# A graph-attention layer: lists loaded on SyncE's queue, the node table awaited by GpSimd alone, fewer chunks per group at the end, and the last block in two passes

### What is the reference?

```
h     = relu(layernorm(x))                       # (6250, 256)
z     = h @ W.T
logit = (z[src] @ a_src) + (z[dst] @ a_dst) + edge_attr @ a_e
e     = leaky_relu(logit, 0.2)
ex    = exp(e - segment_max(e, dst)[dst])
alpha = ex / segment_sum(ex, dst)[dst]
out   = x + segment_sum(alpha[:, None] * z[src], dst)
```

### What was edited?

In the prologue the lists `src` and `dst` are loaded by SyncE, between the loads of x, rather than by ScalarE's queue; the padded copy of `dst` in DRAM is gone (the blocks read `dst` itself, with padding set in SBUF for the first and last block). GpSimd takes three of ten rows per stage instead of two, and converts the line and the lists at other points; VectorE prepares stages two ahead, and several of its operands lie in PSUM. The first two blocks' gather indices are made in the prologue. SyncE no longer waits for the table; GpSimd does, after all engines have gone into the sorted path.

In the sorted path two small copies per block (`id_now`, `d3_now`) go from VectorE to ScalarE, and ScalarE copies `dst_wide` to PSUM, from where `fall` takes one operand. The last groups have fewer chunks (new drift limits, with tests in the prologue), and block 48 runs in two passes: the first nine chunks, then the rest; its edge terms are made a block earlier.

```diff
+DRIFT_AT_END = ((44, 46, 4), (46, 48, 3), (48, 49, 2))
-    NP, ON_PE, ON_POOL = 2, 4, 2
+    NP, ON_PE, ON_POOL = 2, 4, 3
...
                     load(0)
-                    load(1)
-                    sp.wait_ge(weights_in, 48)
-                    for k in range(2, NS):
-                        load(k)
                     (line's three loads)
+                    load(1)
+                    sp.wait_ge(weights_in, 48)
+                    load(2)
+                    for s, ends in ((0, src_rows), (1, dst_rows)):
+                        for p, n in ((0, RB_P), (RB_P, RB - RB_P)):
+                            sp.dma_start(listed[p:p + n, s], ends[p:p + n]).then_inc(rows_in[s], 16)
+                    for k in range(3, NS):
+                        load(k)
-                    sp.dma_start(tenth(dst_pad[FRONT:FRONT + E]), tenth(dst)).then_inc(pads_out, 16)
...
-                    sp.wait_ge(table_out, 32 * NS)
...
-                    for s in range(2):
-                        pool.wait_ge(rows_in[s], 32)
-                        nc.gpsimd.tensor_copy(rows_f[:, s], listed[:, s]).then_inc(rows_cast[s], 1)
...
+                    pool.wait_ge(uv_bc_kept, 1)
+                    dots(0)
+                    cast(0)
+                    dots(1)
+                    cast(1)
                     for k in range(2, NS):
                         dots(k)
...
                     act.wait_ge(ones_made, 1)
+                    nc.scalar.activation(warm[:], ones[:, 0:1], ACT.Sqrt).then_inc(warmed, 1)
...
                 def body():
                     pool.sem_inc(slot_free, 1)
+                    pool.wait_ge(table_out, 32 * NS)
                     steps(pool, one)
...
+    HEAD, HEAD_PARTS = 9, 2
+        if kb == -1 and b < G + 1 - drift.get(w.c, SHARED):
+            return False
+        if kb == 1 and b > drift.get(w.c + 1, SHARED):
+            return False
...
+                        nc.scalar.copy(steps_ps, dst_wide[:, 1 - h]).then_inc(steps_kept, 1)
...
-                    nc.vector.tensor_tensor(fall[:], dst_wide[:, h, 0:WIDE - 1], dst_wide[:, h, 1:WIDE],
+                    left = steps_ps[:, 0:WIDE - 1] if in_psum else dst_wide[:, h, 0:WIDE - 1]
+                    nc.vector.tensor_tensor(fall[:], left, dst_wide[:, h, 1:WIDE],
...
-                    if has(k, 1, NB):
+                    if has(k, 1, NB) and not is_last(k.plus(1)):
                         edge_terms(k.plus(1))
+                    if is_last(k.plus(2)):
+                        edge_terms(k.plus(2))
...
+                    d_side = z_ps[0:PN, :]
+                    nc.vector.tensor_copy(d_side, uv_bc[:, 1, :]).then_inc(d_side_kept, 1)
-                        nc.vector.tensor_tensor_reduce(product[:, n % 2, :], hs[:, t, 0:F], uv_bc[:, 1, :], 1.0, 0.0,
+                        nc.vector.tensor_tensor_reduce(product[:, n % 2, :], hs[:, t, 0:F], d_side, 1.0, 0.0,
```

More of the change, by code:

```diff
@@ L85, in gnn_kernel @@
     assert G * (NW - 1) < NC - 1 and NC <= G * NB - 1
[L86 to L90, removed]
+    WIDE = CH + 2 * HALO
+    FIRST = 5
     RB = (NC - 1) // 10
@@ L123, in gnn_kernel @@
         uv_bc = sb("uv_bc", [PN, 2, F], F32)
+        index = sb("index", [FULL, UNROLL, G], I32)
+        dst_wide = sb("dst_wide", [G, 2, WIDE], I32)
+        gathered = [sem(f"gathered{s}") for s in range(UNROLL)]
         rows = sb("gathered_rows", [FULL, UNROLL, G, ROW], F32)
@@ L128, in gnn_kernel @@
         assert (UNROLL - 1) * G >= TN
-        late_d = [NT * k + j for k in range(NS) for j in range(ON_PE, NT)]
+        wide_set = sem("wide_set")
+        table_out = sem("table_out")
+        late_d = [NT * k + j for k in range(NS) for j in (*range(ON_POOL), *range(ON_POOL + ON_PE, NT))]
         with ExitStack() as ctx:
@@ L180, in gnn_kernel @@
             src_kept = sem("src_kept", ctx)
-            chain = sem("chain", ctx)
+            sums_linked = sem("sums_linked", ctx)
+            roots_linked = sem("roots_linked", ctx)
+            index_made = sem("index_made", ctx)
             pool_product = sem("pool_product", ctx)
@@ L356, in turn @@
                     def turn(k, q):
[L358 removed]
+                        wait(pe, h_made, k.times(NT, ON_POOL + 2 * q + 2))
                         for t in range(2):
@@ L380, in _, with turn_rows @@
                     pe.wait_ge(uv_kept, 1)
[L382 to L391, removed]
+                    def turn_rows(s, q, into):
+                        pe.wait_ge(rows_cast[s], 1)
+                        for b in range(5):
+                            mm = nc.tensor.transpose(into[0:CH, RB * b:RB * b + RB],
+                                                     rows_f[:, s, 5 * q + b, :], ident[0:RB, 0:RB])
+                        mm.then_inc(src_turned if s == 0 else dst_turned, 1)
                     def one(k):
@@ L435, in one @@
                     def one(k):
-                        for j in range(2, 8):
+                        for j in range(2, NT):
                             relu(k, j)
-                            if j in (3, 5):
-                                move(k, (j - 3) // 2)
-                            if j == 7 and k.c + 1 < NS:
+                            if j in (ON_POOL + 3, ON_POOL + 5):
+                                move(k, (j - ON_POOL - 3) // 2)
+                            if j == 3 and k.c == 0:
                                 root(k.plus(1))
-                        relu(k, 8)
-                        relu(k, 9)
+                        if k.c + 2 < NS:
+                            root(k.plus(2))
                         if k.c + 1 < NS:
@@ L462, in _, with keep_src @@
                     act.sem_inc(dots_free, 1)
-                    steps(act, one)
-                    for q in range(2):
-                        act.wait_ge(rows_turned, q + 1)
+                    def keep_src(q):
+                        act.wait_ge(src_turned, q + 1)
                         nc.scalar.copy(src_all[:, 5 * RB * q:5 * RB * (q + 1)],
-                                       turned_rows[q][0:CH, 0:5 * RB]).then_inc(src_kept, 1)
+                                       turned_rows[0][0:CH, 0:5 * RB]).then_inc(src_kept, 1)
+                    for k in range(NS):
+                        if k == 3:
+                            keep_src(0)
+                            act.wait_ge(src_kept, 1)
+                            for n in range(2):
+                                nc.scalar.copy(index[:, n, :], src_all[:, G * n:G * n + G]).then_inc(index_made, 1)
+                        one(Step(k))
+                    keep_src(1)
                 @block.vector
                 def _(dve):
-                    links = 9
                     def dot(k, j):
@@ L504, in edges @@
                         rel = rel_all[:].rearrange("p (k g) -> p k g", g=G)
[L505 to L509, removed]
+                        narrow = [test for k0, k1, drift in DRIFT_AT_END for test in (
+                            (rel[:, k0:k1, drift + 1], ALU.min, -1, 0),
+                            (rel[:, k0 - 1:k1 - 1, G - drift], ALU.max, 1, 1 - WN))]
@@ L510, in edges @@
+                        tests = ((rel[:, 1:NB, 0], ALU.min, -1, -WN), (rel[:, 0:NW, SHARED + 1], ALU.min, -1, 0),
+                                 (rel[:, 0:NW, G - SHARED], ALU.max, 1, 1 - WN), (rel[:, 0:NW, G - 1], ALU.max, 1, 1 - 2 * WN),
+                                 (rise[:, 0], ALU.min, -1, 0), (rise[:, 1], ALU.min, -1, 1), *narrow)
+                        for n, (what, op, m, a) in enumerate(tests):
+                            at = PN if n in (4, 5) else CH
                             nc.vector.tensor_reduce(low[0:at, n:n + 1], what, AX.X, op).then_inc(lows, 1)
-                        dve.wait_ge(lows, 6)
@@ L518, in normal, with spread @@
-                    def normal(k, dots_of=None):
-                        def between(n):
-                            if dots_of is not None and n < ON_DVE:
-                                dot(dots_of, n)
+                        dve.wait_ge(lows, 2 * TESTS)
+                        nc.vector.tensor_reduce(bad[:, TESTS:TESTS + 1], bad[:, 0:TESTS], AX.X, ALU.max).then_inc(bads, 3)
+                    def spread(k):
                         h = k.c % 2
+                        total = nt[f"sum{h}"]
@@ new lines, in spread @@
+                        mean_e, sq_e = (stats[:, :, m] for m in (1, 2))
+                        mean_o, sq_o = (odd[:, :, m] for m in range(2))
+                        nc.vector.tensor_tensor(nt["gap"], mean_e, mean_o, ALU.subtract).then_inc(sums_linked, 1)
+                        nc.vector.tensor_tensor(total, mean_e, mean_o, ALU.add).then_inc(sums_linked, 1)
+                        nc.vector.tensor_tensor(nt["sq"], sq_e, sq_o, ALU.add).then_inc(sums_linked, 1)
+                        wait(dve, sums_linked, k.times(6, 2))
@@ L588, in _ @@
                     nc.vector.tensor_copy(uv_bc[:], uv_bc_ps[0:PN]).then_inc(uv_bc_kept, 1)
```

(106 more changed lines are left out.)

274 lines of the change are left out of this document (139 added, 135 removed).

### What does the profiler show before the change?

How to read it: one execution, slowest core, us unless ns; L and a number is a source line. 1 busy time by engine, 2 the same in 40 slices (tenths; PEclk the granted TensorE clock), 3 DMA queues, 4 the chain that set the end, 5 groups by cost and what they waited for, 6 DMA issues and landing times.

```text
span 1148.8 us, 16837 instructions
## 1 busy us (share of the span) xinstructions
PE 894.5 (78%) x4885; PEld 720.3 (63%) x4885; DVE 823.8 (72%) x2629; ACT 461.1 (40%) x575; POOL 821.4 (72%) x897
## 2 busy tenths in 40 slices
PE   4603788887888788788788788788888788788886
PEld 3602666666666666676667576666666567666665
DVE  6864577677686777686786786786776786876864
ACT  5635253353353443343443443433533533533500
POOL 1757777777777777777777777777777777777760
PEclk9556888988989989988989898889889898898898
DMA  9576555755656656656656556557556556566540
GB/s 251 182 222 190 151 155 158 199 155 160 195 154 175 182 154 180 177 154 175 180 156 194 159 153 190 167 159 196 156 160 195 154 160 196 153 170 188 151 110 17
DMA packets 174533, 193.43 MB, mean 168 GB/s; under 512 B 124212, under 2 KB 139634, under 8 KB 173873
## 3 DMA queue, kind: packets, MB, share of 16 engines
q0 software_dynamic: 39888, 109.82, 34.5%
q1 hardware_dynamic: 131938, 82.16, 25.1%
q10 hardware_dynamic: 2682, 1.15, 0.5%
HBM read 179.97 MB, written 13.52 MB: 168 GB/s over the span
## 4 chain that ended last, share of the span: by engine, by line
POOL 54%; issue 20%; PE 9%; DVE 9%; ACT 1%; DMA 0%; POOLq 0%; DVEq 0%; ACTq 0%
POOL gathered_rows L854 54%; PE acc L895 8%; DVE wts L1060 7%; PE z_ps L928 1%; DVE ef_a L1040 1%; DMA gathered_rows<-node_table,index 0%; PE aggT_ps L920 0%; ACT agg L996 0%; PE turn_bank L912 0%; DVE o L1120 0%; DVE fall L1036 0%; ACT ex L1003 0%; DVE leaky L1105 0%; DVE below L1108 0%; DVE both L1102 0%
## 5 line engine op out<-in xcount | busy, mean ns | idle before, releaser
L854 POOL DMA_INDIRECT gathered_rows<-node_table,index x831 | 790.6, 951 | 261.2 <-issue 252.5
L895 PE MATMUL acc<-gathered_rows,wts 128*128 128x257 f32 x2814 | 747.2, 423 | 139.9 <-DVE wts L1060 127.1
L895 PEld LDWEIGHTS acc<-gathered_rows,wts 128*128 128x128 f32 x2814 | 584.2, 214 | 257.6 <-DVE wts L1060 138.3
L1060 DVE TENSOR_SCALAR wts<-held_ps,rel,ex 128x128 f32<-128x128 f32 x1407 | 452.8, 399 | 14.0 <-ACT ex L1003 13.4
L981 ACT ACTIVATE apart<-dst_bc,id_now 128x2176 bf16<-128x2176 int16 x147 | 184.1, 1315 | 8.6 <-DMA dst_wide<-dst_pad 8.1
L986 ACT ACTIVATE is_dst<-apart,one_col 128x2176 bf16<-128x2176 bf16 x147 | 184.2, 1315 | 2.1
L1003 ACT ACTIVATE ex<-below 128x17 f32<-128x17 f32 x49 | 10.7, 218 | 330.0 <-DVE below L1108 326.3
L996 ACT ACTIVATE agg<-acc,den 128x256 f32<-128x256 f32 x49 | 23.2, 473 | 272.9 <-DVE den L1070 272.9
L1083 DVE TENSOR_TENSOR r<-gathered_rows,ee 128x17 f32<-128x17 f32 x49 | 9.0, 184 | 129.2 <-DMA gathered_rows<-node_table,index 129.0
L1092 DVE TENSOR_TENSOR_SCAN fwd<-cut,turn_bank 17x191 f32<-17x191 f32 x49 | 26.4, 539 | 73.3 <-PE turn_bank L912 73.3
L1040 DVE TENSOR_TENSOR ef_a<-ef,held_ps 128x1088 f32<-128x1088 f32 x49 | 62.1, 1268 | 0.0
(11 more groups left out here) (119 smaller groups left out, 419.4 us busy)
## 6 DMA issues: line engine op xcount, KB each, us to landing
dst_bc<-dst_pad SPq DMA_DIRECT2D x49, 544.0 KB
ef<-in_edge_attr SPq DMA_DIRECT2D x48, 544.0 KB
gathered_rows<-node_table,index POOLq DMA_INDIRECT x831
x_now<-in_x SPq DMA_DIRECT2D x48, 128.0 KB, 5.4
out<-o SPq DMA_DIRECT2D x48, 128.0 KB, 2.0
node_table<-gathered_rows SPq DMA_DIRECT2D x5, 1128.8 KB
x_all<-in_x SPq DMA_DIRECT2D x10, 560.0 KB
dst_wide<-dst_pad SPq DMA_DIRECT2D x49, 17.0 KB
```

The source lines that it names most:

```text
L854: pool.indirect_dma_start(out=rows[:, s, j, :], **on_row(table, index[:, s, j:j + 1])).then_inc(gathered[s], 16)
L895: mm = nc.tensor.matmul(acc[:, w.c % 2, 0:F + 1], wts[:, n, :], rows[0:CH, chunk // G % UNROLL, chunk % G, 0:F + 1], start=(n == first), s ...
L1060: ins = nc.vector.tensor_scalar(wts[:, n, :], iota_ps[:, at:at + WN], rel[:, h, b:b + 1], ex[:, h, b:b + 1], ALU.is_equal, ALU.mult)
```

### What were the times without the change?

| what | value |
|---|---|
| time, median of 3 | 1151.79 us (1149.98 to 1151.8) |
| the profiled execution | 1150.6 us, span 1148.8 us |
| mean granted TensorE clock | 0.871 of full speed |
| busy: TensorE, VectorE, ScalarE, GpSimd | 78%, 72%, 40%, 72% of the span |
| chain that ended last | GpSimd 54%, issue 20%, TensorE 9%, VectorE 9%, ScalarE 1% |

### What was expected?

The prediction took one chain as the bound: prologue, 831 back-to-back gathers on GpSimd at about 1.25 us each, and the work behind the last. 1151.8 - 11 - 3 - 12 = 1126 us, range 1117 to 1136.

### What happened to the run time?

Faster: a run takes 1.3% less time than it did.

The changed kernel takes 1137.66 us (median of four, 1136.54 to 1139.27) against 1151.8 us: a ratio of 0.9865, 95% interval 0.9848 to 0.9883, some 14 us faster. The forecast was 1126 us, with a range of 1117 to 1136; the gain is a little over half of the 26 us that were summed up.

The account below looks back on a forecast made before the run.

Parts of the forecast that it names:

- the 26 us that were summed up: Whole kernel: 11 us before the gathers, 3 us in them and 12 us behind them, taken from 1151.8 us.
- the middle term: In the 831 gathers: operands moved to PSUM and copies moved to ScalarE save about 3 us.
- both outer terms: Before the first gather 11 us less, and behind the last gather 12 us less.
- Behind the last gather: From the last r to the end: 31.5 us fall to some 19 us, 12 us less.
- I count some 19 us: From the last r to the end, with nine chunks treated ahead, edge terms earlier and fewer chunks; 31.5 us before.
- Before the first gather: Prologue: 7 us from the dots and 4 us from the hand-over, 11 us less in all.
- 7 us from the dots: Prologue: GpSimd no longer stands 14.67 us for the dst list, but its dots grow to three rows; 7 us gained.
- 4 us for the hand-over: Last dot to first gather, 8.36 us before: only the table's landing stays between them; 4 us gained.
- In the gathers: Mean gather 951 ns where most rows show 945; some of that goes, about 3 us over 831 gathers.
- The strongest way to the other side: Block loop: ScalarE's added copies lengthen every block by over 3.2 us, giving some 1155 us; chance of slower 0.03.
- VectorE's 2.6 us of slack: Per block: VectorE waits some 2.6 us for gathers, 129 us in all, so savings inside a block gain nothing by themselves.

### Why the forecast had the direction right and the size wrong

The main cause of the measured outcome: the kernel won about 4 us in each of three stretches (4.1 us before the first gather, 3.7 us in the gathers, 3.5 us behind the last one, by the traces), where 11, 3 and 12 were forecast. (They add up to 11.3 us; the medians differ by 14.1 us, since the changed kernel's profiled execution was the longest of its four.) Before the first gather the table's last store came to hang on ScalarE, which is done at 59.02 us where it was done at 59.53; behind the last gather VectorE comes to the last chunks 13.4 us after the last gather's start, where a kernel that waits for them comes after some 4 us. The direction, the bound (831 gathers back to back at 1.25 us), and the middle term were right; both outer terms were sized as if only the engine that was looked at set them.

**Behind the last gather: forecast 12 us, got 3.5 us by the traces and 4 to 5 us by undoing it.** The forecast let the last r (VectorE's first operation on a block's gathered rows) start when the gathers land, as before. The step that failed is "I count some 19 us" from there to the end. The count itself was right: from the last r to the end are 18.6 us. But that r starts 13.4 us behind the last gather's start (11.2 to 12.6 us in four other runs with two passes), where a single pass starts it 3.7 to 4.0 us behind, when its data are there. VectorE has block 47's 23 weights (7.4 us) and the whole first pass of block 48 (10.3 us from its r to the second one) to do first, and block 47 itself reaches its weights only at 1100.5 us. With one pass and the fewer chunks kept, the last r came 3.7 us behind the last gather's start and 27.8 us before the end, together 31.5 us, against 29.9 to 32.0 us in the five traces with two passes. In the traces the fewer chunks make most of the gain (32.1 us from the last r to the end with the whole end put back, 27.8 us with fewer chunks in one pass), and the two passes mostly shift work. In time it looks the other way: the run with one pass was 0.25% above the changed kernel and 0.33% above a run with two passes and the edge terms, like it, in their old place (ratios 0.989, 0.9865 and 0.9857, intervals overlapping), so the two passes may be worth 3 to 4 us. How the end's 4 to 5 us divide stays open; that they are not 12 does not.

Making block 48's edge terms (those that need no gathered row) a block earlier, which was counted as a gain, stands in VectorE's order in front of window 45's denominator. TensorE then stands idle for 5.17 us, and its next ten matmuls run slowly. TensorE's timeline in the changed kernel:

```profile
1091.08 0.69 PE L965 MATMUL turned_bank<-ident,agg 128*128 128x128 f32 x2 [5.17 <-ACT agg L1077]
1091.56 4.40 PE L936 MATMUL acc<-gathered_rows,wts 128*128 128x257 f32 x10
...
1096.98 2.33 PE L936 MATMUL acc<-gathered_rows,wts 128*128 128x257 f32 x10
```

Busy time by window (its length, then TensorE, its weight loads, VectorE, ScalarE, GpSimd; then the granted clock, the DMA share and GB/s), same kernel: 0.53 is nearly the lower level of 1.2 GHz, 1.00 is 2.4 GHz.

```profile
1091.00:1096.00 5.00, 4.92 (x13) 4.04 (x14) 0.09 (x2) 0.39 (x2) 3.78 (x5) 0.53 0.39 105
1096.00:1101.00 5.00, 4.24 (x45) 3.37 (x43) 2.32 (x8) 0.22 (x1) 3.78 (x5) 1.00 0.41 110
```

With the edge terms put back, TensorE stood idle for 2.08 us, and the ten matmuls were slow even so (3.93 us, granted clock 0.67 from 1086 to 1091 us): what the early terms cost is idle time, and at most a small part of the slow matmuls. Block 47's weights came 4.2 us earlier against the last gather and the end was 2.1 us shorter in the trace, but the time (0.9857 against 0.9865) did not move beyond its interval. It is a small part of the miss at most.

**Before the first gather: forecast 11 us, got 4.1.** Two steps failed. "7 us from the dots": GpSimd's last dot ended 4.6 us earlier (57.95 instead of 62.51 us), since GpSimd now waits for ScalarE's relu in each of its last four stages (3.98, 1.94, 2.45 and 1.70 us). "4 us for the hand-over": nothing; from the last dot to the first gather it was 8.36 us and is 8.78. The forecast let GpSimd's dots release the table, as they did before. After the change TensorE's dots do: ScalarE has copied them at 59.02 us, 1.1 us behind GpSimd, and only then can the last store go, which takes 6.4 us to land; the first gather follows 0.95 us later. Before, the last store's issue (63.55 us) and the sorted path's first instruction (68.83 us) were 5.3 us apart, landing and block's end together, and the index copies and the rest took 2.0 us more. So the change saved some 1 us of those 2.0, and a longer landing and ScalarE's lateness took it back. And ScalarE is no quicker through its five stages: from its first relu to that copy it took 43.0 us before (16.58 to 59.53) and takes 44.1 us now (14.89 to 59.02). It starts 1.7 us earlier and no longer stands 2.8 us while TensorE turns the lists, but now it waits for variances that VectorE has to make two stages ahead, and for TensorE's dots. Waits in the first 70 us of the changed kernel (engine and line, for whom, total us, times, longest; the first of the four, 1.75 us, lies before the first relu):

```profile
ACT std L426 <- DVE var L559: 8.0, 4, 3.1
...
ACT gathered_rows L455 <- PE dots_ps L383: 2.9, 3, 1.7
```

With the square roots put back in their old order, ScalarE finished 5 us earlier, and the first gather started only 1.8 us earlier (64.92 us, where traces with the prologue unchanged have 65.3 to 66.7), because the table's store then took 9.1 us to land. SyncE's loads of the first two blocks, which no longer wait for the table, are part of that: with a wait for the table in front of them the store took 6.8 us, the first gather started at 63.25 us, and the kernel still took the same time (ratio 0.9849 both). So ScalarE's order and the DMA traffic lie close behind each other, and the removal of one shows the next.

One of the variances is late for another reason. The chain that leads to the first gather runs through SyncE's issue of the dst list and the load of x for stage 3 that stands behind it (start, length, what, in the changed kernel):

```profile
14.51 5.06 SPq L273
...
21.86 10.14 DMA x_all<-in_x
...
35.78 0.21 ACT std L426
```

The forecast had the lists off this path altogether. ScalarE waits 2.03 us for that variance. No run loads the lists behind x with ScalarE's start unchanged, so what a better place would give stays open.

**The lists' move is what makes the prologue's gain possible.** With the same loads issued from ScalarE's queue again, everything else as changed, the kernel took 1147.42 us (ratio 0.9948): ScalarE could not begin before 20.33 us and the first gather came at 74.62 us. The Trainium skill (DMA: Bandwidth & Descriptors, Issuing engines are not separate DMA queues) says that DMAs from different engines share the same 16 DMA engines, and that spreading them saves only the sequencer's issue time, which is usually small beside the DMA itself. No run here tests the first half. The issue time was not small in this run: issuing the lists held ScalarE for 18 us, the first gather came 7.9 us later than in the changed kernel, and the kernel took 10 us longer.

**In the gathers: forecast 3 us, got 3.7.** Right, by the gathers' lengths: before, 37 of the 831 gathers took over 0.97 us, 4.9 us more in all than at 0.945 us each; after, 10 of them and 1.0 us. The clearest of them are the seven behind the first, beside VectorE's late products, which read two SBUF operands before and one SBUF and one PSUM operand after. GpSimd's timeline of the kernel before:

```profile
73.70 1.08 POOL L854 DMA_INDIRECT gathered_rows<-node_table,index  x1 [0.30 <-issue]
75.09 1.08 POOL L854 DMA_INDIRECT gathered_rows<-node_table,index  x1 [0.30 <-issue]
```

And of the changed kernel at the same place in its sequence, beside the same products:

```profile
69.46 0.95 POOL L894 DMA_INDIRECT gathered_rows<-node_table,index  x1 [0.31 <-issue]
70.71 0.95 POOL L894 DMA_INDIRECT gathered_rows<-node_table,index  x1 [0.30 <-issue]
```

The Trainium skill (SBUF — State Buffer, SBUF: two separate sides) says that VectorE and GpSimd share one pair of SBUF ports, and that a VectorE operation with two SBUF inputs takes it against a GpSimd operation that reads SBUF. The traces agree in direction, 1.08 us against 0.95; the operands were not put back alone, so which of the moved operations did it stays argued.

**The strongest way to the other side did not come.** The forecast's case for a slower kernel was that ScalarE's added copies lengthen every block past VectorE's 2.6 us of slack. They did not: VectorE's wait for gathers rose from 129.0 to 158.4 us.

### What carries over to other kernels?

When work is split so that a part can go ahead, count when the engine that does it is free, not when its data land: here the work behind the last data was 9.2 us shorter and started 7.5 to 9.6 us later. When a wait is taken off one engine's path, look for what comes second in the same wait: the table's store hung on three engines, and GpSimd's 4.6 us ended 1 us in front of ScalarE's copy. And an order that prepares two stages ahead on one engine can put that wait into the in-order stream of another.

### What did the runs show of the hardware that was not expected?

Issuing the load of the dst list (rows of 512 bytes, two DMAs) took the issuing engine 6.61 us on SyncE in the changed kernel, 6.64 us on ScalarE before, and 12.05 us on ScalarE in the run that moved the lists back to its queue; two loads of a few bytes behind it then took 2.1 us each to issue, against 0.33 us on SyncE in the changed kernel. The rows alone do not make it: the src list, of the same shape and issued just before, took 0.81 us on SyncE, and 1.46 and 1.52 us on ScalarE. That the loads already queued hold the issue up is likely, but no run varies them alone.

TensorE's granted clock fell after short idle times near the end. In the run with one pass it idled 2.08 us, and its next ten matmuls took 3.98 us instead of 2.33 at a granted clock of 0.57 (the window from 1107 to 1111 us):

```profile
1106.78 0.44 PE L965 MATMUL turned_bank<-ident,agg 128*128 128x128 f32 x2 [2.08 <-ACT agg L1077]
1107.06 3.98 PE L936 MATMUL acc<-gathered_rows,wts 128*128 128x257 f32 x10
```

In the run with the edge terms put back, an idle time of 2.08 us was followed by ten such matmuls in 3.93 us, and 19 us before it one of 2.10 us by ten in 2.34 us, so the idle time alone does not tell which it will be.
